# Attention on one core: where TensorE's sums over values stand within a cycle

### Which function is being tuned?

```python
scores = jnp.einsum('bhqd,bhkd->bhqk', q, k)
scores = jnp.where(causal, -jnp.inf, scores)
weights = jax.nn.softmax(scores / jnp.sqrt(jnp.float32(dh)), axis=-1)
out = jnp.einsum('bhqk,bhkd->bhqd', weights, v)
```

### Which lines change?

In each cycle TensorE takes the sums of the cycle before directly behind the first maxima product, ahead of the second pair of scores and the second maxima product. Nothing else differs; ScalarE's, VectorE's and GpSimd's programs and all waits are the same.

```diff
                     if 0 <= ahead < QUADS:
                         form_one(ahead, 2 * pair)
+                    if 1 <= cycle <= CYCLES:
+                        weigh(cycle - 1)
                     for h in range(2 if 0 <= cycle < CYCLES else 0):
                         scores(QH * cycle + 2 + h)
                     if 0 <= ahead < QUADS:
                         form_one(ahead, 2 * pair + 1)
-                    if 1 <= cycle <= CYCLES:
-                        weigh(cycle - 1)
```

### What did one profiled run look like?

The page is one execution under the profiler, slowest core; times in us unless marked ns, Lnnn a source line. Parts: engine busy times, 40 slices in busy tenths (PEclk is TensorE's granted clock), DMA queues, the critical chain, the costliest instruction groups (busy, mean ns, idle before and its releaser), DMA issues. The chain is left out here.

```text
span 1636.1 us, 46781 instructions
## 1 busy us (share of the span) xinstructions
PE 1369.0 (84%) x19078; PEld 638.3 (39%) x19078; DVE 1291.1 (79%) x4153; ACT 909.3 (56%) x1702; POOL 513.3 (31%) x954
## 2 busy tenths in 40 slices
PE   4679999999989999988999999999844776778667
PEld 2323333233323323332333333333323655566656
DVE  1288887796887778687776867787489999999996
ACT  2137777667766766775676766677741322333222
POOL 4314334444543555444343333232400000000000
PEclk9569999899999999998999999999976766777668
DMA  6444114012300231221022122010000000000000
GB/s 150 143 129 146 50 42 146 31 45 87 105 31 31 89 100 48 73 96 39 30 89 89 59 89 89 31 60 2 2 1 3 3 10 11 10 10 4 10 11 16
DMA packets 76469, 90.29 MB, mean 55 GB/s; under 512 B 9165, under 2 KB 56598, under 8 KB 75806
## 3 DMA queue, kind: packets, MB, share of 16 engines
q1 hardware_dynamic: 71786, 84.86, 16.2%
q10 hardware_dynamic: 4468, 2.43, 0.5%
HBM read 46.62 MB, written 39.86 MB: 53 GB/s over the span
## 5 line engine op out<-in xcount | busy, mean ns | idle before, releaser
L1197 ACT ACTIVATE probs<-psum 128x512 f32<-128x512 f32 x1152 | 613.4, 602 | 241.8 <-PE psum L1479 239.2
L976 DVE TENSOR_REDUCE neg_two<-psum 128x2 f32<-128x1024 f32 (+3 forms) x480 | 499.8, 1079 | 107.9 <-PE psum L1422 104.0
L1479 PE MATMUL psum<-qop,kop 112*128 112x512 bf16 (+7 forms) x1536 | 371.7, 337 | 27.6 <-ACT probs L1197 26.2
L887 POOL TENSOR_SCALAR_AFFINE_SELECT probs<-probs 128x256 f32<-128x256 f32 (+1 forms) x640 | 229.2, 365 | 350.2 <-ACT probs L1197 333.0
L1499 PE MATMUL psum<-probs,vop 128*32 128x512 f32 (+3 forms) x3072 | 319.9, 512 | 7.9 <-ACT out_sb L1204 3.7
L976 DVE TENSOR_REDUCE neg_max<-psum 128x2 f32<-128x768 f32 (+3 forms) x224 | 195.0, 915 | 108.1 <-PE psum L1422 107.7
L1422 PE MATMUL psum<-kop,qop 48*128 48x512 bf16 (+3 forms) x1536 | 235.9, 346 | 5.0 <-DVE neg_two L976 2.6
L1479 PEld LDWEIGHTS psum<-qop,kop 112*128 112x128 bf16 (+1 forms) x1536 | 110.1, 99 | 247.6 <-ACT probs L1197 134.4
L2205 PE MATMUL psum<-x_wts,x_hot_a 64*64 64x16 f16 x7168 | 100.1, 194 | 101.3 <-issue 79.1
L2205 PEld LDWEIGHTS psum<-x_wts,x_hot_a 64*64 64x64 f16 x7168 | 94.7, 145 | 109.3 <-issue 85.3
L1408 PE MATMUL psum<-mask_a,ident 64*64 64x128 bf16 (+1 forms) x2048 | 92.5, 226 | 34.5 <-DMA kop<-k_products 13.8
(11 more groups left out here) (253 smaller groups left out, 1620.7 us busy)
## 6 DMA issues: line engine op xcount, KB each, us to landing
q_products<-p_parts SPq DMA_DIRECT2D x28, 384.0 KB, 3.4
k_products<-p_parts SPq DMA_DIRECT2D x28, 384.0 KB, 3.8
qop<-q_products SPq DMA_DIRECT2D x64, 144.0 KB
kop<-k_products SPq DMA_DIRECT2D x62, 144.0 KB
qop<-q_products SPq DMA_DIRECT2D x64, 96.0 KB
kop<-k_products SPq DMA_DIRECT2D x62, 96.0 KB
q_products<-p_parts SPq DMA_DIRECT2D x14, 256.0 KB, 3.0
k_products<-p_parts SPq DMA_DIRECT2D x14, 256.0 KB, 3.9
```

The costliest lines, as they stand in the source:

```text
L887: nc.gpsimd.affine_select(out=block_of, in_=block_of, compare_op=ALU.is_ge, fill=0.0, base=0, pattern=[[0, block_of.shape[1]], [1, P]], ch ...
L976: ins = nc.vector.tensor_reduce(dst, ring_pair(job)[:, :, at:at + len(pairs) * w] .rearrange("p b (i k) -> p b i k", k=w), AX.X, ALU.max, ...
L1197: nc.scalar.activation(probs[:, n % PBUF, :], score[n % SCORES], ACT.Exp, scale=float(DH) ** -0.5).then_inc(exped, 1)
L1479: last = nc.tensor.matmul(score[n % SCORES][:, at:at + wide], kop[quad % OPS][rows, place(h), key * P:(key + 1) * P], qop[quad % OPS][rows ...
```

### What were the times without the change?

| | before |
|---|---|
| median of three runs | 1629.83 us (1629.81 to 1633.75) |
| the profiled execution | 1637.84 us, span 1636.1 us |
| mean granted TensorE clock | 0.881 |
| busy: PE | 1369.0 us (84%) |
| busy: DVE | 1291.1 us (79%) |
| busy: ACT | 909.3 us (56%) |
| busy: POOL | 513.3 us (31%) |

### Faster or slower?

Change in run time: +10.2%.

The changed kernel takes 1799.49 us (median of four runs, 1795.88 to 1804.49) against 1631.79 us (four runs of the kernel before): a ratio of 1.102 (95% interval 1.0996 to 1.1044), 168 us slower. The direction was forecast, but the loss is nearly three times the +58 us, and lies outside the range of 1660 to 1714 us.

What follows compares the result with a forecast made beforehand. TensorE, in program order, was taken to bound the attention. 71 us of pauses for the copy, less 15 us of waits coming back, plus a few microseconds of lost slack, were put at +58 us net: 1688 us, between 1660 and 1714.

Steps and rivals of the forecast that it cites:

- The direction: The whole kernel's time: slower, with a chance of 0.89; within 0.3% 0.05, faster by over 0.3% 0.06.
- the +58 us: Net loss forecast for the whole kernel, giving 1688 us.
- The pause at the copy: At c = 1 and c = 4 TensorE stands still 1.21 and 1.04 us before the sums, 71 us in all.
- Less slack towards VectorE and the masks: At some cycles, masks on GpSimd and maxima on VectorE have less slack, and copies come later: a few microseconds.
- TensorE's clock: No term in the prediction, which counted TensorE's pauses before the sums at their length, 71 us.
- What comes back: At the second scores and the sums, part of 24.3 us score waits and 3.5 us copy waits: 15 us.
- The way to the other side: Copies lie earlier than read and the sums hide the score waits without a stall: 1615 us; faster had 0.06.

### Why the direction was right and the size wrong

The main cause of the +168 us is the wait of the sums over values for ScalarE's copy of the output bank, in two cycles of nine. With the sums moved in these two cycles alone the kernel is 97 us slower (ratio 1.0594); with the whole change, but with ScalarE's copies made two exponentials earlier, it takes 1692.92 us and not 1799.49, and the wait for the copy falls from 79.9 to 9.0 us. Between the first maxima product and the sums the old order had 1.0 to 1.2 us of other work for TensorE, which takes its matmuls in program order (the Trainium skill, "PSUM — Partial Sum Buffer", section "Engine vs sequencer instructions", says the same; the trace agrees, for no score starts during the 1.74 us in which the sums of a cycle wait).

Point by point:

- **The pause at the copy was the right mechanism, and its own length was nearly right.** The prediction had 71 us of pauses in 63 places; the trace has 79.9 us in 56, on average 1.43 us and not 1.04 to 1.21. In half of the pauses ScalarE had begun other work shortly before (1.58 us on average, the others 1.27). What was missing are the consequences. Moved alone, these cycles cost 97 us: beside 65 us of additional pauses, the transposition of the maxima waits 14 us longer for VectorE and the sums 8 us longer for GpSimd's masks.
- **Less slack towards VectorE and the masks was taken as "a few microseconds", and this term failed.** The prediction called TensorE's waits small and named those for exponentials and for the copy; the waits for VectorE at the ring of banks, 31.5 us in the kernel before, it did not list, and they became 71.4 us. With the sums moved in the other seven cycles alone the loss is 45 us (ratio 1.0275). In that trace the waits for VectorE are 24 us longer, those of the sums for masks 10 us, and TensorE's busy time 17 us. The masks are not the main part: moved only in the three cycles whose sums need neither mask nor copy, the sums cost 29 us (1.018), with 24.5 us more of waits for VectorE; in the four that need masks, 11 us (1.0068). By the program, the sums in the old place stood between a cycle's second maxima product and the next cycle's first job in the ring of banks; there VectorE takes the second maximum and then its other work of the cycle. In the new place they stand between the two products. That this order is why VectorE is met late was read from the program and the waits; no run changed VectorE's order.
- **TensorE's clock was left out, and this step failed.** The prediction counted pauses at their length. In the changed kernel the granted clock from 300 to 900 us is 0.89 and not 0.96, it falls 33 times there and not 10 (16 of the 33 at the end of a pause for the copy), and TensorE's busy time is 52 us longer with the same instructions. With the pauses filled by 252 unneeded matmuls the clock there is 0.94, the kernel takes 1766.10 us (ratio 1.0781 against 1.102), and TensorE's other work is 45 us shorter than in the changed kernel; with the copies made earlier it is 41 us shorter. The pauses for the copy alone hardly cost clock (busy time +6 us), the seven other cycles alone +17 us; together they cost 52. The 29 us of busy time beyond the two parts (52 - 6 - 17) fit the 26 us by which the whole loss exceeds the sum of their losses, as far as one traced execution of each can show it. Why pauses for the copy alone leave the clock nearly whole stays open.
- **What comes back was put too high.** The waits of the scores for exponentials fell by 20 us (26.2 to 5.9), but in the new place the sums wait for the same exponentials, up to 12 us; about 8 us are left, where the prediction had 15 us for this and the earlier copy waits together.
- **The way to the other side did not occur.** The prediction had allowed that ScalarE is ahead at the copies; the pauses of 1.43 us instead of 1.04 to 1.21 show it later than in the order before.

In one sum over the profiled executions: +76 us copy, +40 us ring for VectorE, +14 us masks and up to +12 us exponentials at the sums, -20 us at the scores, and +52 us of busy time make 174; waits for loaded operands that became shorter (19.0 to 4.8 us) take 14 off, which leaves 160 of a measured 158 us; smaller waits in both directions are left out.

### What carries over to other kernels?

In an engine that takes its work in order, move a group forward only when all its inputs are ready at the new place, and look for the rare ones: a wait in two cycles of nine made most of this loss, and moving the copy that it waits for ahead by two exponentials gave 107 to 114 us back. When a busy TensorE gets new pauses, count them at more than their length, for other waits shift behind them and the clock can fall too; busy time that grows with the same instructions is the sign. What a group hides by standing where it stands (here, as read from the program, VectorE's work behind its second maximum) is lost when it moves, even if it waits for nothing itself.

### Not expected of the hardware

With pauses of at most 1.8 us at the copy the granted clock from 300 to 900 us was 0.89 where it had been 0.96, and additional work in these pauses made the kernel faster: 252 unneeded matmuls were busy for 67.3 us, and the kernel took 33 us less by the medians (39 us by the ratios of 1.102 and 1.0781). The same pauses alone, without the seven other cycles' waits, left the clock at 0.95 in the same stretch.
